# Sparse rows scattered to their tokens' places by GpSimd, and summed from plain loads

## The chip, the cores and the metric

The kernel runs on one core of one Trainium2 chip. The metric is the device time of one execution in microseconds (us); lower is better. Engines are called as the profile calls them: PE (TensorE), DVE (VectorE), ACT (ScalarE), POOL (GpSimd), and SP (SyncE), which here only issues DMAs.

## What is computed

The reference, cut to what matters: `x` is 8 x 512 tokens of 256 words in float32, taken as 4096 tokens.

```python
x = x + 0.5 * ffn(layernorm(x))       # "f1" below
x = x + attn(layernorm(x))            # a recurrence over 512 steps; adds its own input too
x = x + 0.5 * ffn(layernorm(x))       # "f2" below

def ffn(x):                           # x: 4096 x 256
    shared = (silu(x @ sw1) * (x @ sw3)) @ sw2
    rw, sel = top_k(x @ router_w.T + experts_bias, 2)   # 2 of 8 experts for each token
    cw = softmax(rw)
    moe = sum over the two chosen experts of cw * ((silu(x @ w1[e]) * (x @ w3[e])) @ w2[e])
    return moe + shared
```

## The kernel before, in words

The program is `ffn` (f1), `attention`, `ffn` (f2), each a block in which every engine has its own instruction list; at a block's end all engines meet. Work is ordered by hand: the lists, and semaphores that one engine counts up and another waits for.

In `ffn` the tokens are worked on in **items** of 256. There are 16 shared items (all tokens, the shared expert) and 39 sparse items (`SPARSE`): the router's choices are sorted into 8192 pairs of token and expert, each expert's share rounded up to whole items, which makes 39 x 256 = 9984 **slots**, some of them unused. An item is, on PE, 48 matmuls up (L458), 24 down (L473) and 8 transposes of the next item's rows (L383); DVE and ACT form the gated hidden rows between them (L870, L872, L878 on DVE, L651, L658 on ACT). f1 runs 12 shared items, 39 sparse, 4 shared; f2 runs 8, 39 and 8.

The places that the change touches:

- **Which token sits in which slot.** DVE's `slots` gives each token its two slots (`slot_f`, copied to `g.slot` as integers). `tokens_of_slots` on PE multiplies one-hot matrices, 128 matmuls into one 128 x 78 piece of PSUM, so that every slot gets its token's number; `decode` on DVE (L862, L863) turns it into integers `g.tok`, and `tok_ok` lets POOL begin. POOL builds part of the one-hot matrices itself (L371).
- **Sparse rows in.** POOL issues, for each sparse item, two indirect DMAs of 128 rows of 1 KB (L986) from the normalised rows in memory into one of two buffers; the third item and later ones wait until PE has transposed the rows two items back.
- **Sparse rows out.** ACT copies the finished item from PSUM to one of two staging buffers (`y_stage`, L674) and counts `y_sp`; SP stores it with one 256 KB DMA to the slots' own rows in `slot_outputs` (L1021). The staging buffer is free when the store has landed (`y_out`). In f1 SP also saves split weights for f2 (L1031) between these stores, and after the last of them loads the gate weights of `attention` in 19 DMAs of 256 KB into four buffers (L224), each as soon as PE has transposed what was in its buffer.
- **The sums.** When all stores have landed, POOL issues 64 indirect DMAs (L997), for each of 32 token tiles of 128 tokens one for the first and one for the second expert, each 128 rows of 1 KB from the token's slot, into 8 buffers. `combine(t)` on DVE waits for the two and adds both, times their shares, to `x` (L930, two instructions); in f1 it also takes the tile's statistics (L178). DVE does some tiles after each of the last shared items (3 in f1, 4 in f2), the rest at the end; in f1 each of 19 tiles at the end is followed by two instructions of `g.gates.low` (L254), the low halves of the gate weights that PE has transposed (L234).
- **The result.** In f2, SP waits for the last shared item's sum (`y_sh`, L885) and then, for each quarter of the tiles, for its 16 `combine` instructions, and stores it with 8 DMAs of 128 KB (L1049).

## Time and profile before

| | us |
|---|---|
| median of 3 runs (lowest to highest) | 2005.68 (2005.43 to 2009.68) |
| the profiled execution, its own device time | 2009.04 |
| its span, first to last instruction | 2007.3 |
| mean granted TensorE clock | 0.935 of full speed |
| busy: PE, DVE, POOL, ACT | 1629.2, 1408.8, 917.3, 842.6 |

The span runs as f1 up to 668, `attention` up to 1439, f2 up to 2007. The busy shares are means over these three; the two stretches that this change is about are the ends of f1 (575 to 668) and of f2 (1905 to 2007). The profiled execution lies 3.4 us above the median of the runs, so a sum is made against 2009.04 and the difference then taken from 2005.68.

### The profile page before, as it was taken

The page shows a single profiled execution, that of the slowest core. Times are in us where ns is not written, and L with a number is a line of the kernel's source. Part 1 is how long each engine was busy: PE and PEld are TensorE (multiplying, and loading weights), DVE is VectorE, ACT ScalarE, POOL GpSimd, SP SyncE. Part 2 cuts the span into 40 slices and gives each one's busy share as a digit, 9 for nine tenths or more (in the row PEclk, how much of TensorE's full clock was granted, in tenths as well). Part 3 has the DMA queues.
Part 4 walks back from the last instruction along what each step waited for, and adds up shares of the span by engine and source line. Part 5 has one row for each costly group of instructions (what it writes and reads, how often), then busy time and mean ns, then how long its engine had stood idle before and what let it go on. Part 6 is the DMA issues. An engine that isn't in the chain of part 4 may idle for free. (4 is left out here: it accounts for less than half of the span.)

```text
span 2007.3 us, 43396 instructions
## 1 busy us (share of the span) xinstructions
PE 1629.2 (81%) x14384; PEld 1271.8 (63%) x14385; DVE 1408.8 (70%) x4222; ACT 842.6 (42%) x1554; POOL 917.3 (46%) x1293
## 2 busy tenths in 40 slices
PE   2573999999994488888888888885277899999983
PEld 2463899999983345555555555553266799999972
DVE  6564454554468479999999999999768445544474
ACT  4553544444433244444444444442252344444430
POOL 1257422222137467777777777775006322222075
PEclk9996999999995799999999999997569999999997
DMA  9500223222235199898989988998070122222135
GB/s 193 196 1 22 64 79 94 94 94 94 89 98 177 51 232 223 230 229 224 223 226 234 226 222 233 223 225 207 11 271 3 48 63 63 63 63 63 45 101 155
DMA packets 214619, 273.67 MB, mean 136 GB/s; under 512 B 78672, under 2 KB 194128, under 8 KB 210128
## 3 DMA queue, kind: packets, MB, share of 16 engines
q1 hardware_dynamic: 200720, 234.65, 43.9%
q0 software_dynamic: 13760, 37.26, 6.8%
q8 instruction: 76, 1.25, 0.3%
q14 instruction: 63, 0.52, 0.1%
HBM read 149.70 MB, written 122.16 MB: 135 GB/s over the span
## 5 line engine op out<-in xcount | busy, mean ns | idle before, releaser
L458 PE MATMUL psum<-work,expert_weights 128*128 128x256 f16 x5280 | 627.4, 277 | 35.6 <-DVE work L872 29.2
L458 PEld LDWEIGHTS psum<-work,expert_weights 128*128 (+1 forms) x5280 | 522.9, 99 | 107.4 <-issue 18.3
L1194 PE MATMUL psum<-gate_weights,work 128*128 128x272 f16 (+1 forms) x3840 | 481.2, 270 | 10.2 <-POOL work L1433 6.9
L1194 PEld LDWEIGHTS psum<-gate_weights,work 128*128 128x128 f16 x3840 | 314.6, 98 | 124.3 <-issue 66.7
L986 POOL DMA_INDIRECT work<-token_rows,tokens_of_slots x156 | 147.7, 947 | 469.1 <-PE psum L383 442.2
L870 DVE SCALAR_TENSOR_TENSOR work<-work,psum 128x512 f32<-128x512 f32 x220 | 150.9, 686 | 290.5 <-ACT work L651 290.3
L473 PE MATMUL psum<-expert_weights,work 128*128 (+1 forms) x2640 | 328.3, 275 | 8.0 <-DVE work L878 8.0
L473 PEld LDWEIGHTS psum<-expert_weights,work 128*128 128x128 f16 x2640 | 255.4, 99 | 38.6 <-issue 7.7
L658 ACT ACTIVATE work<-work 128x512 f16<-128x512 f32 x220 | 138.5, 630 | 336.6 <-DVE work L872 336.6
L878 DVE TENSOR_TENSOR work<-work 128x512 f16<-128x512 f32 x220 | 159.2, 724 | 166.7 <-ACT work L658 166.7
L1342 ACT ACTIVATE expert_weights<-psum 128x544 f32<-128x544 f32 x256 | 159.8, 624 | 202.0 <-PE psum L1227 202.0
L1495 DVE TENSOR_REDUCE work<-psum 128x16 bf16<-128x272 f32 x512 | 219.9, 430 | 27.8 <-PE psum L1194 27.8
L1554 DVE TENSOR_REDUCE psum<-expert_weights 128x16 f32<-128x272 f32 x512 | 227.2, 444 | 16.7
L651 ACT ACTIVATE work<-psum 128x512 f32<-128x512 f32 x220 | 130.7, 594 | 228.9 <-PE psum L458 228.9
L1411 POOL TENSOR_TENSOR work<-expert_weights 128x512 f32<-128x512 f32 x128 | 169.4, 1324 | 100.8 <-ACT expert_weights L1342 100.8
L1549 DVE TENSOR_TENSOR expert_weights<-expert_weights,psum 128x256 f32<-128x256 f32 x512 | 209.3, 409 | 4.2 <-DMA expert_weights<-gates 4.1
L1414 POOL TENSOR_TENSOR work<-work 128x256 f32<-128x256 f32 (+2 forms) x384 | 183.8, 479 | 30.1
L997 POOL DMA_INDIRECT work<-slot_outputs,slots_of_tokens x128 | 125.5, 981 | 121.3 <-DMA slot_outputs<-gate_weights 80.7
L872 DVE SCALAR_TENSOR_TENSOR work<-work,psum 128x512 f32<-128x512 f32 x220 | 151.0, 687 | 7.6
L1347 ACT ACTIVATE work<-psum 32x128 bf16<-32x128 bf16 x256 | 67.8, 265 | 197.3 <-PE psum L1221 197.2
L1221 PE MATMUL psum<-work 128*32 128x128 bf16 x256 | 58.8, 230 | 91.8 <-DVE work L1495 91.8
L1221 PEld LDWEIGHTS psum<-work 128*32 128x32 bf16 x256 | 23.7, 92 | 163.9 <-DVE work L1495 161.2
(153 smaller groups left out, 1633.7 us busy)
## 6 DMA issues: line engine op xcount, KB each, us to landing
gates<-expert_weights SPq DMA_DIRECT2D x128, 576.0 KB, 6.5
expert_weights<-gates SPq DMA_DIRECT2D x128, 576.0 KB, 7.5
slot_outputs<-gate_weights SPq DMA_DIRECT2D x78, 256.0 KB, 2.1
expert_weights<-in_w SPq DMA_DIRECT2D x18, 512.0 KB, 10.8
split_weights<-expert_weights SPq DMA_DIRECT2D x18, 512.0 KB, 2.8
expert_weights<-split_weights SPq DMA_DIRECT2D x1, 9216.0 KB, 37.1
token_rows<-gate_weights SPq DMA_DIRECT2D x2, 4096.0 KB, 15.1
expert_weights<-in_W_a SPq DMA_DIRECT2D x17, 256.0 KB, 4.2
```

The costliest lines, as they stand in the source:

```text
L458: last = pe.matmul(ps[:, h, c * ITEM:(c + 1) * ITEM], g.wf[:, bass.ds(wbase + off, P)], xt[par][:, lx, k], start=(i == 0), stop=(i == 5))
L473: last = pe.matmul(yp[:, par, s * D:(s + 1) * D], hb[2 * par + h][:, lh, c, s * P:(s + 1) * P], g.wf[:, bass.ds(wbase + off, D)], start=(h ...
L870: dve.scalar_tensor_tensor(out=hid[h], in0=hid[h], scalar=1.0, in1=gp[:, h], op0=ALU.add, op1=ALU.mult).then_inc(s_ok, 1)
L872: dve.scalar_tensor_tensor(out=hid[h], in0=hid[h], scalar=AS / (2 * WS * WS), in1=up_[:, h], op0=ALU.mult, op1=ALU.mult).then_inc(hid_ok, 1)
L878: dve.tensor_tensor(hb[2 * par + h][:, 1].rearrange("p c t -> p (c t)"), hid[h], hb[2 * par + h][:, 0].rearrange("p c t -> p (c t)"), ALU. ...
L1194: last = pe.matmul(out, left[:, l, k], right[r][:, k], start=(i == 0), stop=(i == 5))
L1342: act.activation(gate[par][:, 2 * j:2 * j + 2, 0:GATE], lp[r][:, :, 0:GATE], ACT.Exp, scale=1.0 / WS).then_inc(ex_ok, 1)
L1411: pool.tensor_tensor(t4, e[:, :, :, 1:9], e[:, :, :, 9:17], ALU.add).then_inc(tr, 1)
L1414: pool.tensor_tensor(tree[:, :, 0:wd], tree[:, :, 0:wd], tree[:, :, wd:2 * wd], ALU.add).then_inc(tr, 1)
L1495: dve.tensor_reduce(mx[r][:, h % 2 * M:h % 2 * M + M], lp[r][:, h % 2, 0:GATE].rearrange("p (i j) -> p i j", j=M + 1), AX.X, ALU.max).then ...
L1549: dve.tensor_tensor(rows[:, :, 1:], rows[:, :, 1:], prev.unsqueeze(1).broadcast_to((P, M, M)), ALU.mult).then_inc(sc, 1)
L1554: dve.tensor_reduce(dots, rows, AX.X, ALU.add).then_inc(sc, 1)
```

## The change

Every slot now also gets a **place**: the row of its token and rank in a memory tensor laid out as (first or second expert, token), followed by spare rows for unused slots. To find it, `tokens_of_slots` writes first and second choices to two 128 x 78 pieces of PSUM instead of one, the token numbers are shifted so that none is zero, and `decode` forms token (`g.tok`) and place (`g.place`) from the two. `g.slot` is gone.

ACT's staged item is no longer stored by SP: POOL scatters it with two indirect DMAs of 128 rows to those places (`scatter`, L1007 of the changed kernel), between its gathers, which run five items ahead. A staging buffer is free when both have landed. The 64 gathers of the sums are gone; SP loads for each tile both rows of every token with one 256 KB DMA (L1062) into one of four buffers, and in f2 stores each quarter of the result between these loads. In f1 the 19 loads of gate weights move from SP to POOL, and the saves of split weights on SP wait for `y_sp` alone.

```diff
-GATHERS = 8
+FETCHES = 4
+GATHER_AHEAD = 5
...
+        pool.iota(g.iota_i[:, c + TILES + P:c + TILES + P + SLOT_TILES], pattern=[[P, SLOT_TILES]],
+                  base=2 * BATCH * TIME - BATCH * TIME // 2, channel_multiplier=1).then_inc(self.made, 1)
...
-        dve.tensor_copy(g.token, g.iota_i[:, c:c + TILES])
+        dve.tensor_copy(g.ms, g.iota_i[:, c:c + TILES]).then_inc(self.token_raw, 1)
...
+        dve.tensor_copy(g.unused, g.iota_i[:, c + TILES + P:c + TILES + P + SLOT_TILES])
+        dve.wait_ge(self.token_raw, 1)
+        dve.scalar_tensor_tensor(out=g.token, in0=g.ms, scalar=0.0, in1=g.ms, op0=ALU.is_ge, op1=ALU.add)
...
             def first_free(nh):
-                return 16 * nh
+                return 32 * nh
...
-                then(dve.tensor_copy(g.slot, slot_f))
...
             def decode():
                 dve.wait_ge(inv_ok, PAIRS // CHUNK)
-                then(dve.tensor_scalar(token_f, rp[:, 0:SLOT_TILES], BATCH * TIME / 2.0, None, ALU.add))
+                by_first, by_second = rp[:, 0:SLOT_TILES], rp[:, SLOT_TILES:2 * SLOT_TILES]
+                then(dve.tensor_copy(place, by_first))
+                then(dve.tensor_tensor(owner, place, by_second, ALU.add))
+                then(dve.scalar_tensor_tensor(out=behind, in0=owner, scalar=0.0, in1=owner, op0=ALU.is_gt, op1=ALU.subtract))
+                then(dve.tensor_scalar(token_f, behind, -1.0, BATCH * TIME / 2.0, ALU.mult, ALU.add))
                 then(dve.tensor_copy(g.tok, token_f))
                 dve.engine_nop().then_inc(tok_ok, 1)
+
+                then(dve.scalar_tensor_tensor(out=behind, in0=owner, scalar=0.0, in1=g.unused, op0=ALU.is_equal, op1=ALU.mult))
+                then(dve.tensor_scalar(place, by_second, 0.0, float(BATCH * TIME), ALU.not_equal, ALU.mult))
+                then(dve.tensor_tensor(place, place, token_f, ALU.add))
+                then(dve.tensor_tensor(place, place, behind, ALU.add))
+                then(dve.tensor_copy(g.place, place))
+                dve.engine_nop().then_inc(pos_ok, 1)
...
             def combine(t):
+                r = t % FETCHES
+                dve.wait_ge(gat_in[r], 16 * (t // FETCHES + fetched_earlier) + 16)
...
-            for n in range(SPARSE):
+            def gather(n):
...
-            pool.wait_ge(y_out[0], 16 * (SPARSE // 2 + 1))
-            pool.wait_ge(y_out[1], 16 * (SPARSE // 2))
-            for t in range(TILES):
-                for k in range(2):
-                    n = 2 * t + k
-                    r = n % GATHERS
-                    if n >= GATHERS:
-                        pool.wait_ge(added, n - GATHERS + 1)
-                    pool.indirect_dma_start(gat[r], None, g.outs,
-                                            bass.IndirectOffsetOnAxis(ap=g.slot[:, k * TILES + t:k * TILES + t + 1], axis=0)
-                                            ).then_inc(gat_in[r], 16)
+            def scatter(n):
+                pool.wait_ge(y_sp, n + 1)
+                for s in range(2):
+                    c = 2 * n + s
+                    pool.indirect_dma_start(g.outs, bass.IndirectOffsetOnAxis(ap=g.place[:, c:c + 1], axis=0),
+                                            yst[n % 2][:, s * D:(s + 1) * D], None).then_inc(y_out[n % 2], 16)
+
+            for n in range(GATHER_AHEAD):
+                gather(n)
+            pool.wait_ge(pos_ok, 1)
+            for n in range(SPARSE):
+                if n + GATHER_AHEAD < SPARSE:
+                    gather(n + GATHER_AHEAD)
+                scatter(n)
+            if first:
+                pool.wait_ge(w_saved, 16 * SAVES)
+                pool.wait_ge(dn_done, 2 * (early + SPARSE))
+                for n in range(len(g.gates.groups)):
+                    g.gates.load(pool, n)
...
+            sp.wait_ge(y_out[0], scatters[0])
+            sp.wait_ge(y_out[1], scatters[1])
+            results = g.outs[0:2 * BATCH * TIME].rearrange("(k t p) d -> p t k d", k=2, p=P)
+            for t in range(TILES):
+                if t >= FETCHES:
+                    sp.wait_ge(added, 2 * (t - FETCHES) + 2)
+                sp.dma_start(gat[t % FETCHES].rearrange("p (k d) -> p k d", k=2), results[:, t]).then_inc(gat_in[t % FETCHES], 16)
+                if final and t % ROUND == FETCHES - 1 and t >= ROUND:
+                    store_result(t // ROUND - 1)
             if final:
-
-                sp.wait_ge(y_sh, SHARED)
...
+                store_result(TILES // ROUND - 1)
```

`store_result(r)` waits for the r-th quarter of the sums (`y_sh` and `added`) and issues its 8 stores.

How the instructions lie now, at three places. **POOL in f1**, from the last split of expert weights on; before:

```order
L67 TENSOR_TENSOR expert_weights<-work,expert_weights 128x1024
L67 TENSOR_TENSOR expert_weights<-gate_weights,expert_weights 128x1024
L986 DMA work<-token_rows,tokens_of_slots 128x256 x78
L997 DMA work<-slot_outputs,slots_of_tokens 128x256 x64
L267 UNCONDITIONAL_BRANCH
```

The same list with the change, its end from the last gather on (ahead of it, after 12 gathers, two scatters and two gathers take turns):

```order
L1007 DMA expert_outputs<-gate_weights,places_of_slots 18176x256 x2
L1000 DMA work<-token_rows,tokens_of_slots 128x256 x2
L1007 DMA expert_outputs<-gate_weights,places_of_slots 18176x256 x12
L231 DMA expert_weights<-in_W_a 128x2x256 x17
L231 DMA expert_weights<-in_W_v 128x2x256
L231 DMA expert_weights<-in_W_out 128x2x256
L274 UNCONDITIONAL_BRANCH
```

78 scatters have come between the 78 gathers, the 64 gathers of the sums have gone, and the gate loads stand in their place.

**SP in f2**, from the load of the saved weights on; before (the rows between the branches are a loop):

```order
L1016 DMA expert_weights<-split_weights 128x2x18432
L1025 UNCONDITIONAL_BRANCH
L1025 ISA
L1021 ISA
L1021 DMA slot_outputs<-gate_weights 128x2x256
L1020 REGISTER_ALU
L1021 ISA
L1021 DMA slot_outputs<-gate_weights 128x2x256
L1025 REGISTER_ALU
L1025 COMPARE_AND_BRANCH
L1021 DMA slot_outputs<-gate_weights 128x2x256 x3
L1049 DMA out<-x_tokens 16x8x256 x32
```

With the change:

```order
L1038 DMA expert_weights<-split_weights 128x2x18432
L1062 DMA work<-expert_outputs 128x2x256 x12
L1053 DMA out<-x_tokens 16x8x256 x8
L1062 DMA work<-expert_outputs 128x2x256 x8
L1053 DMA out<-x_tokens 16x8x256 x8
L1062 DMA work<-expert_outputs 128x2x256 x8
L1053 DMA out<-x_tokens 16x8x256 x8
L1062 DMA work<-expert_outputs 128x2x256 x4
L1053 DMA out<-x_tokens 16x8x256 x8
```

The item stores are gone, and three quarters of the result are stored between the loads of the sums.

**DVE in f2 at `decode`**; before, and then with the change:

```order
L885 SCALAR_TENSOR_TENSOR x_tokens<-psum,x_tokens 128x512
L862 TENSOR_SCALAR gate_weights<-psum 128x78
L863 CAST tokens_of_slots<-gate_weights 128x78
L864 ISA
L870 SCALAR_TENSOR_TENSOR work<-work,psum 128x512
```

```order
L868 COPY work<-psum 128x78
L869 TENSOR_TENSOR work<-work,psum 128x78
L870 SCALAR_TENSOR_TENSOR work<-work 128x78
L871 TENSOR_SCALAR gate_weights<-work 128x78
L872 CAST tokens_of_slots<-gate_weights 128x78
L873 ISA
L875 SCALAR_TENSOR_TENSOR work<-work,places_of_unused_slots 128x78
L876 TENSOR_SCALAR work<-psum 128x78
L877 TENSOR_TENSOR work<-work,gate_weights 128x78
L878 TENSOR_TENSOR work<-work 128x78
L879 CAST places_of_slots<-work 128x78
L880 ISA
```

Five instructions instead of two stand ahead of `tok_ok` (the first ISA row), and five more follow.

## Rows read from the trace of the kernel before

**Rows 1.** Timeline of POOL, end of f2: start, duration, instruction [idle before, releaser].
```profile
1908.03 0.94 POOL L997 DMA_INDIRECT work<-slot_outputs,slots_of_tokens  x1 [40.34 <-DMA slot_outputs<-gate_weights]
...
1988.97 0.94 POOL L997 DMA_INDIRECT work<-slot_outputs,slots_of_tokens  x1 [0.30 <-issue]
```

**Rows 2.** Timeline of DVE, end of f2.
```profile
1914.67 2.45 DVE L930 SCALAR_TENSOR_TENSOR x_tokens<-work,expert_shares,x_tokens 128x256 f32<-128x256 f32 x5
...
1941.43 0.68 DVE L870 SCALAR_TENSOR_TENSOR work<-work,psum 128x512 f32<-128x512 f32 x1
...
1947.45 4.02 DVE L930 SCALAR_TENSOR_TENSOR x_tokens<-work,expert_shares,x_tokens 128x256 f32<-128x256 f32 x8
1951.39 0.68 DVE L870 SCALAR_TENSOR_TENSOR work<-work,psum 128x512 f32<-128x512 f32 x1
...
1992.86 0.48 DVE L930 SCALAR_TENSOR_TENSOR x_tokens<-work,expert_shares,x_tokens 128x256 f32<-128x256 f32 x1 [0.71 <-DMA work<-slot_outputs,slots_of_tokens]
```

**Rows 3.** Line L1049, the result's stores: ns min/median/max, first and last start.
```profile
L1049 SPq DMA_DIRECT2D out<-x_tokens x32: 343/656/1093, 1982.6 to 2004.1; - x32
...
DMA to landing us min/median/max: 2.6/2.9/4.0
```

**Rows 4.** Timeline of DVE, end of f1.
```profile
606.90 0.43 DVE L178 BATCH_NORM_STATS2 stats<-x_tokens 128x6 f32<-128x256 f32 x1
...
608.34 0.43 DVE L178 BATCH_NORM_STATS2 stats<-x_tokens 128x6 f32<-128x256 f32 x1
...
612.97 0.88 DVE L254 SCALAR_TENSOR_TENSOR gate_weights<-psum,scaled_norm_weights,gate_weights 128x256 f16<-128x256 f32 x2 [0.74 <-ACT gate_weights L246]
...
615.20 0.86 DVE L254 SCALAR_TENSOR_TENSOR gate_weights<-psum,scaled_norm_weights,gate_weights 128x256 f16<-128x256 f32 x2
...
664.95 0.43 DVE L178 BATCH_NORM_STATS2 stats<-x_tokens 128x6 f32<-128x256 f32 x1
```

**Rows 5.** Timelines of ACT and of PE, late sparse items of f2.
```profile
1880.19 0.58 ACT L674 ACTIVATE gate_weights<-psum 128x512 f32<-128x512 f32 x1
...
1896.80 0.58 ACT L674 ACTIVATE gate_weights<-psum 128x512 f32<-128x512 f32 x1
...
1881.23 0.61 PE L383 MATMUL psum<-identity,work 128*128 128x128 f16 x8
```

**Rows 6.** Line L986, the sparse gathers of both ffns: ns min/median/max.
```profile
L986 POOL DMA_INDIRECT work<-token_rows,tokens_of_slots x156: 940/945/1079, 229.9 to 1866.7; - x156
```

**Rows 7.** Page, part 6: DMA issues, KB each, median us from issue to landing.
```profile
slot_outputs<-gate_weights SPq DMA_DIRECT2D x78, 256.0 KB, 2.1
...
work<-token_rows,tokens_of_slots POOLq DMA_INDIRECT x156, 2.8
...
router_bias<-in_bias POOLq DMA_DIRECT2D x1, 4.0 KB, 9.2
```

**Rows 8.** Line L224, gate loads of 256 KB by SP, end of f1.
```profile
DMA to landing us min/median/max: 2.7/4.0/5.1
```

**Rows 9.** Window: length; busy PE, PEld, DVE, ACT, POOL; PEclk, DMA share, GB/s.
```profile
612.00:640.00 28.00, 16.02 (x67) 11.50 (x66) 24.75 (x60) 14.10 (x34) 21.30 (x22) 0.56 0.79 244
```

**Rows 10.** Timelines of DVE and POOL at `decode`: f2, then f1, then the program's start.
```profile
1560.64 0.24 DVE L862 TENSOR_SCALAR gate_weights<-psum 128x78 f32<-128x78 f32 x1 [1.90 <-PE psum L429]
1560.91 0.20 DVE L863 CAST tokens_of_slots<-gate_weights 128x78 uint32<-128x78 f32 x1
1561.45 1.03 POOL L986 DMA_INDIRECT work<-token_rows,tokens_of_slots  x1 [2.19 <-DVEq L864]
...
1564.90 0.69 DVE L870 SCALAR_TENSOR_TENSOR work<-work,psum 128x512 f32<-128x512 f32 x1 [3.79 <-ACT work L651]
...
198.14 0.69 DVE L870 SCALAR_TENSOR_TENSOR work<-work,psum 128x512 f32<-128x512 f32 x1 [3.09 <-ACT work L651]
...
18.31 0.20 DVE L192 RECIPROCAL rstd<-std 128x8 f32<-128x8 f32 x1 [1.18 <-ACT std L589]
```

**Rows 11.** Timeline of PE, end of f1: transposes of one group of gate weights.
```profile
637.11 1.09 PE L234 MATMUL psum<-identity,expert_weights 128*128 128x128 f32 x4 [1.16 <-DVE gate_weights L254]
```

More of the change, by code:

```diff
@@ L41 @@
 CHUNK = 16
+SAVES = (SPARSE - 3) // 2
 BY_VECTOR = 4
@@ L334, in ffn @@
         gat_in = g.gat_in
-        def gathers_with(r):
-            return len(range(r, PAIRS, GATHERS))
+        fetched_earlier = 0 if first else TILES // FETCHES
+        scatters = [2 * 16 * len(range(r, SPARSE, 2)) for r in range(2)]
         piece = [w[:, 0:PART], g.late[:, 8192:8192 + PART]]
@@ L362, in ffn @@
         token_f = g.late[:, 9472:9472 + SLOT_TILES]
+        owner, behind, place = (w[:, 3072 + n * SLOT_TILES:3072 + (n + 1) * SLOT_TILES] for n in range(3))
         rounds = [(r, r + ROUND) for r in range(0, TILES, ROUND)] if first else [(0, TILES)]
```

75 lines of the change are left out of this document (29 added, 46 removed).

## The prediction, made before the changed kernel ran

> **What bounds the kernel now.** I read the page first: the chain that ended last is PE work through the sparse items, but its last pieces, at the end of f2, are POOL's L997 and the transfers it starts. So I went to the timelines of POOL, DVE and SP at the two ends of an ffn, where the change works.
>
> At the end of f2 POOL issues 64 gathers from 1908.03 to 1988.97, one each (1988.97 - 1908.03) / 63 = 1.28 us: 0.94 busy, 0.30 between two [rows 1]. That is 2.57 per tile, two gathers each. DVE has its own pace beside it: a shared item with four tiles of sums takes 1951.39 - 1941.43 = 9.96 where no transfer was late, 4.02 of it for the eight sums [rows 2]. POOL needs 10.3 for four tiles, so DVE runs into POOL again and again, and at the end it has nothing else left: the last sum starts at 1992.86, released by a gather [rows 2]. All 32 stores of the result begin after 1982.6, when the last shared item has been added, 656 ns apart in the median, the last at 2004.1, landing 2.9 after its issue [rows 3].
>
> At the end of f1 DVE is nearer to its own limit: with the gate weights' low halves a tile takes 615.20 - 612.97 = 2.23, without them 608.34 - 606.90 = 1.44, less than POOL's 2.57; its last statistics end at 664.95 + 0.43 = 665.38 [rows 4].
>
> In between, a sparse item takes (1896.80 - 1880.19) / 2 = 8.30, set by PE, which the chain follows through all of them [rows 5], and POOL is busy for two gathers of 0.95 of it [rows 6].
>
> **The change, part by part, in us of the profiled execution.**
>
> *End of f2, up to the last sum.* The staged copy of the last sparse item starts one item after 1896.80, at 1905.1, and ends at 1905.7 [rows 5]. Now POOL scatters it: two issues at 1.25 (0.95 + 0.30). A scatter is not in the trace; its issue is taken as a gather's [rows 6], its landing as between the store's 2.1 and the gather's 2.8 [rows 7], and I take 2.8, since it comes from the same queue. That gives 1905.8 + 1.25 + 2.8 = 1909.9. SP then loads. A 256 KB load of 1 KB rows by SP took 2.7 to 5.1, median 4.0 [rows 8]; with 4.0 the first tile is there at 1914.0, before DVE asks at 1914.67 [rows 2]. The next ones come 1.05 apart at the 244 GB/s that a stretch of both kinds of transfer reached [rows 9], and DVE takes 4.02 / 4 = 1.0 per tile. The first four tiles end at 1918.7, six more items at 9.96 at 1978.4. A load starts when DVE has done the tile four before, and has 9.0 until its tile is wanted, so 4.0 is hidden; even behind eight stores (8 x 0.656 = 5.2) it would be 0.2 late. Only the last four tiles follow at once, after the last shared sum: tile 28 waits for a load issued at 1975.4, landing 1979.5; the last lands at 1982.5 and is added at 1983.5, against 1992.86 + 0.48 = 1993.34: **-9.8**.
>
> *End of f2, the stores.* 24 of the 32 now go between the sums. The last eight: 0.2 to start, 7 x 0.656 = 4.6, landing 2.9, and 0.3 as before from there to the span's end (2004.1 + 2.9 = 2007.0 against 2007.3) [rows 3]. 1983.5 + 8.0 = 1991.5 instead of 2007.3; of the 15.8 together, **-6.0** is the stores'. With 343 ns and 2.6 it is 5.5 instead of 8.0; with 1093 ns and 4.0, 12.2.
>
> *End of f1.* The loads start as far after the staged copy as in f2, where they come in time, so I count nothing there. From the first low half at 612.97 on DVE works at its own pace: the 19th begins 18 x 2.23 later, at 653.1, and ends at 653.9, and four tiles of 1.44 bring it to 659.7 instead of 665.38 [rows 4]: **-5.7**. POOL's pace goes, DVE's own work is next. The lower bound is 0 (below, with the gate loads).
>
> *`decode` and the start.* In f2, POOL's first gather waits for `decode` and PE for that gather [rows 10], so the three more instructions ahead of `tok_ok` count whole: 1560.91 - 1560.64 = 0.27 each, 0.8; the cast to `g.slot` that is gone gives back 0.2: **+0.6**. All eight more take 8 x 0.27 = 2.2, inside DVE's next idle times of 3.79 (f2) and 3.09 (f1) [rows 10]; without that cover they would cost 1.4 more each time. In f1 `tok_ok` has room, POOL still splits weights then. At the start DVE gets two more instructions and a wait, about 0.5, inside 1.18 of waiting for ACT [rows 10]; uncovered, +0.5.
>
> *Sparse items.* The store leaves SP, where it waited for nothing but the copy. On POOL an item now has four issues, 4 x 1.25 = 5.0 of 8.30, which PE's pace covers [rows 5, 6]. In order: PE's transposes at 1881.23 free a buffer, two gathers go from 1882.1 to 1884.6, two scatters to 1887.1, landing by 1888.7. Their buffer is wanted for the copy at 1896.80, 8 later; before, the store had landed some 6 earlier. The gathers keep their place ahead of the scatters: a gather five items ahead waits for the transposes, a scatter for the copy before that, both in the same item. I count **0**. POOL's price from which this breaks is in the rival below.
>
> Sum: -9.8 - 6.0 - 5.7 + 0.6 = **-20.9**: 2009.04 becomes 1988.1. The profiled execution lies 3.4 above the median of the runs; from 2005.68 the median becomes **1984.8**.
>
> **The rivals.**
>
> *The gate loads become f1's bound.* They move to POOL's queue, where a plain load of only 4 KB took 9.2 to land at the crowded start [rows 7], against 4.0 on SP [rows 8]. Four buffers are each held for one landing and one group's transposes of 1.09 [rows 11], so a group comes every (L + 1.1) / 4, which is over DVE's 2.23 from L = 7.8. At 9.2 it is 2.58, 19 x 0.35 = 6.6 lost, more than the 5.7: 1984.8 + 6.6 = 1991.4. Against it: DMA share was 0.79 at 244 GB/s in that stretch [rows 9], nothing more is moved there now, and POOL's gathers land in 2.8 [rows 7]. The Trainium skill ("DMA: Bandwidth & Descriptors", Issuing engine by pattern) names the Sync engine for simple loads and calls that path generally faster; the first-byte figures there, about 1 us against 0.6, would add 0.4 to L by that page, an estimate, which moves nothing while L stays under 7.8. 10 in 100.
>
> *POOL becomes the sparse items' bound, slower.* If each of POOL's issues waits for DVE's instructions beside it, four issues no longer fit: (8.30 - 5.0) / 4 = 0.82 more for each is the point from which it decides. In the trace the longest sparse gather took 1.079, 0.13 over the median [rows 6], so the rows speak against it. Were it 0.90, 78 items would pay 4 x 0.08 = 0.3 each, 25 in all, and the gain is gone: 2010; at 1.4, 2.3 each: 2165. The Trainium skill ("SBUF — State Buffer", SBUF: two separate sides) has a rule that speaks against this change: descriptors of DMAs issued from POOL can't be written while a DVE instruction in a two-port mode holds a shared port pair, and one of 620 ns took about 3100 ns that way. The 156 sparse gathers here agree only so far that none came near it. 5 in 100.
>
> *It does nothing.* If the loads, reading rows that were just written one by one, took as long as the gathers' pace allows, over 9.0 for each, DVE would wait as before and f2's stores alone would be won, perhaps lost again to the waits: within 0.2% of 2005.68. No SP load of this size landed later than 5.1 [rows 8]. 3 in 100.
>
> **How the numbers follow.** The forecast has 82 in 100. Its own range: from landings of 2.7, store pitch 343 ns and landing 2.6 and DVE alone setting the last sum, at 1983.0 (f2 -18.8, f1 -5.7, +0.6: 1981.8) to landings of 5.1 (+1.1), store pitch 1093 ns with landing 4.0 (+4.2) and `decode` and the start uncovered (+1.9): 1992. The first rival's 1991.4 lies at its edge. The range is 1981 to 1992; the two last cases, 8 in 100, lie outside, and I leave some 8 for sizes beyond the rows. 0.2% is about what a measurement of this kernel tells from no change: under 2001.7 is faster, over 2009.7 slower. Faster: 82 + 10 = 92; same 3; slower 5.
>
> **What would show it.** Right: POOL's scatters at about 0.95 and landed in under 3; PE's sparse items still 8.30 apart; f2's shared items 9.96 with no wait for loads; DVE's f1 tiles at 2.23 and 1.44; 24 stores issued before the last shared sum; the last sum some 8 before the span's end. Wrong: ACT's staged copy waiting for scatters, POOL without idle time in the sparse items, PE waiting for gate loads in f1 with DVE behind it, or DVE waiting for `expert_outputs` in the middle of f2's shared items.

## The result, and the profile after

The changed kernel takes 1980.67 us in the median of four runs (1978.72 to 1982.95), the kernel before 2006.89 in four runs beside it (2005.43 to 2009.68): a ratio of 0.9868, 95% interval 0.9851 to 0.9885, so 26.2 us less. The forecast was 1984.8, in a range of 1981 to 1992. The direction and the mechanism held; the median lies 4.1 under the forecast and just under the range.

The profiled executions are 1981.81 (span 1980.1) and 2009.04 (span 2007.3). In what follows, the *tail* of an ffn is what DVE does from the first shared item's result on that it adds to `x` behind the sparse items (the *first add*), and a *burst* is a run of sums one behind another. Cut at the same places of the program, the two spans differ so:

| stretch | before | after | difference | forecast |
|---|---|---|---|---|
| start to the first add of a shared item in f1's tail | 584.40 | 581.43 | -3.0 | 0 |
| from there to the end of f1's last statistics | 80.98 | 73.34 | -7.6 | -5.7 |
| from there to the first add in f2's tail | 1248.69 | 1250.39 | +1.7 | +0.6 |
| from there to the end of the last sum | 79.27 | 67.30 | -12.0 | -9.8 |
| from there to the span's end | 13.96 | 7.64 | -6.3 | -6.0 |
| sum | | | -27.2 | -20.9 |

DVE's timeline at the end of f2, the answer to [rows 2] (start, duration, instruction, in brackets the idle time before it and its releaser; x8 is a run of eight):

```profile
1905.16 0.69 DVE L901 SCALAR_TENSOR_TENSOR x_tokens<-psum,x_tokens 128x512 f32<-128x512 f32 x1
1905.76 3.75 DVE L944 SCALAR_TENSOR_TENSOR x_tokens<-work,expert_shares,x_tokens 128x256 f32<-128x256 f32 x8
1909.42 0.68 DVE L886 SCALAR_TENSOR_TENSOR work<-work,psum 128x512 f32<-128x512 f32 x1
...
1919.10 0.68 DVE L886 SCALAR_TENSOR_TENSOR work<-work,psum 128x512 f32<-128x512 f32 x1
...
1967.49 0.68 DVE L901 SCALAR_TENSOR_TENSOR x_tokens<-psum,x_tokens 128x512 f32<-128x512 f32 x1
1968.38 1.92 DVE L944 SCALAR_TENSOR_TENSOR x_tokens<-work,expert_shares,x_tokens 128x256 f32<-128x256 f32 x4 [0.21 <-DMA work<-expert_outputs]
1970.54 1.92 DVE L944 SCALAR_TENSOR_TENSOR x_tokens<-work,expert_shares,x_tokens 128x256 f32<-128x256 f32 x4 [0.24 <-DMA work<-expert_outputs]
```

No sum of f2 waits for a load before the last shared item; a shared item with its four tiles takes 1919.10 - 1909.42 = 9.68 instead of 9.96, its eight sums 3.75 instead of 4.02. Only the last four tiles wait, 0.21 and 0.24, and the last sum ends at 1970.54 + 1.92 = 1972.46. At the end of f1, the answer to [rows 4]:

```profile
581.43 0.68 DVE L901 SCALAR_TENSOR_TENSOR x_tokens<-psum,x_tokens 128x512 f32<-128x512 f32 x1
...
584.21 1.00 DVE L944 SCALAR_TENSOR_TENSOR x_tokens<-work,expert_shares,x_tokens 128x256 f32<-128x256 f32 x2 [0.72 <-DMA work<-expert_outputs]
...
609.84 0.88 DVE L261 SCALAR_TENSOR_TENSOR gate_weights<-psum,scaled_norm_weights,gate_weights 128x256 f16<-128x256 f32 x2 [0.60 <-ACT gate_weights L253]
...
612.00 0.86 DVE L261 SCALAR_TENSOR_TENSOR gate_weights<-psum,scaled_norm_weights,gate_weights 128x256 f16<-128x256 f32 x2
...
650.24 0.43 DVE L185 BATCH_NORM_STATS2 stats<-x_tokens 128x6 f32<-128x256 f32 x1
...
651.61 0.43 DVE L185 BATCH_NORM_STATS2 stats<-x_tokens 128x6 f32<-128x256 f32 x1
...
654.34 0.43 DVE L185 BATCH_NORM_STATS2 stats<-x_tokens 128x6 f32<-128x256 f32 x1
```

A tile with low halves takes 612.00 - 609.84 = 2.16 (2.15 in most), without them 651.61 - 650.24 = 1.37; before 2.23 and 1.44. One load is late, that of the tail's second tile, by 0.72. The gate loads on GpSimd never hold DVE up. In the sparse items GpSimd now issues four times, in 5.1 from the start of the first to the end of the last, and then stands idle for 3.2 until the next item; ACT's staged copies are 8.30 apart as before. First POOL's timeline, then ACT's:

```profile
383.34 0.98 POOL L1000 DMA_INDIRECT work<-token_rows,tokens_of_slots  x1 [3.23 <-PE psum L388]
384.63 0.96 POOL L1000 DMA_INDIRECT work<-token_rows,tokens_of_slots  x1 [0.30 <-issue]
385.90 1.22 POOL L1007 DMA_INDIRECT expert_outputs<-gate_weights,places_of_slots  x1 [0.30 <-issue]
387.43 0.99 POOL L1007 DMA_INDIRECT expert_outputs<-gate_weights,places_of_slots  x1 [0.30 <-issue]
```

```profile
381.42 0.58 ACT L680 ACTIVATE gate_weights<-psum 128x512 f32<-128x512 f32 x1
...
389.72 0.58 ACT L680 ACTIVATE gate_weights<-psum 128x512 f32<-128x512 f32 x1
```

The scatters' own line (ns min/median/max) with their landings, and then the page's part 6 on the sums' loads, which landed in 3.1 in the median where the forecast took 4.0:

```profile
L1007 POOL DMA_INDIRECT expert_outputs<-gate_weights,places_of_slots x156: 970/989/1228, 261.7 to 1898.2; - x156
...
DMA to landing us min/median/max: 2.4/2.4/3.6
```

```profile
work<-expert_outputs SPq DMA_DIRECT2D x64, 256.0 KB, 3.1
```

SP's queue at the end of f2: 24 stores lie between the loads, the last eight start 0.08 after the last sum and take 4.82 to issue, the answer to [rows 3]:

```profile
1958.38 6.43 SPq L1053 DMA_DIRECT2D out<-x_tokens  x8
...
1972.54 4.82 SPq L1053 DMA_DIRECT2D out<-x_tokens  x8
```

**What is not the change's.** The first 3.0 us come from the start, where the code of the two kernels does nearly the same. Some 1.7 of them are the clock at PE's first sparse item: its transposes wait for the first gather, and part of what follows ran at a lower clock in the run of before. The window that holds it (length; busy PE, PEld, DVE, ACT, POOL; granted clock, DMA share, GB/s), in before and after:

```profile
232.00:240.00 8.00, 6.02 (x45) 4.58 (x43) 3.30 (x6) 2.66 (x4) 4.10 (x5) 0.79 0.31 90
```

```profile
232.00:240.00 8.00, 7.07 (x69) 6.39 (x70) 4.24 (x7) 2.56 (x4) 3.23 (x4) 1.00 0.29 78
```

Inside the first window the granted clock was 0.50 from 236 to 238, the lower of TensorE's two levels (1.2 of 2.4 GHz), and 1.00 again from 238 to 240. One variant of after (e7 below) fell in the same way, to 0.79 over this window. PE's idle time just ahead of these transposes was 1.98 in before and 1.92 in e7; in the twelve other profiled runs, variants of before among them, it was 1.80 to 1.91, and the clock stayed at 1.00. With the lower clock the two items' transposes lie 244.21 - 234.23 = 9.98 apart in before (e7: 245.42 - 235.43 = 9.99), without it 8.31. The other 1.3 of the 3.0 have no explanation here. In thirteen profiled runs (both kernels and all experiments but the threefold scatter) f1's first add came between 579.55 and 585.61, at 581.31 in a variant of the kernel before and at 585.61 in one of the kernel after. So this is a difference between two executions, not between two kernels. Between the tails the same runs spread from 1247.9 to 1250.6; the three of the kind of before have 1248.6 in the mean, the ten others 1249.9, so that about 1 of the +1.7 may be the change's. The tails themselves repeat to about 1 us where GpSimd does not pace them, and are what the experiments look at.

### The profile page after: what moved, and what is told of

The parts are those of the page before. It is cut to its first block and busy times, and to the rows that moved or that the text cites. A ratio compares the mean times of both kernels' runs of the same rounds, so it can differ in the third digit from the quotient of the medians.

```text
span 1980.1 us, 43135 instructions
## 1 busy us (share of the span) xinstructions
PE 1630.3 (82%) x14384; PEld 1272.2 (64%) x14385; DVE 1412.5 (71%) x4238; ACT 842.2 (43%) x1554; POOL 979.1 (49%) x1341
## 5 line engine op out<-in xcount | busy, mean ns | idle before, releaser
L1000 POOL DMA_INDIRECT work<-token_rows,tokens_of_slots x156 | 151.8, 973 | 278.7 <-PE psum L388 250.8
L1007 POOL DMA_INDIRECT expert_outputs<-gate_weights,places_of_slots x156 | 169.2, 1085 | 97.1 <-ACT gate_weights L680 52.6
```

Source lines behind the costliest of these rows:

```text
L1007: pool.indirect_dma_start(g.outs, bass.IndirectOffsetOnAxis(ap=g.place[:, c:c + 1], axis=0), yst[n % 2][:, s * D:(s + 1) * D], None).then_ ...
```

## Experiments

**Why DVE's sums became shorter.** The forecast's largest miss is in DVE's pace, which the change was not thought to touch. What changed near the sums: the second sum of a tile waited for its own gather and for the first sum, and now for the first sum alone; and GpSimd no longer issues beside them. The order of DVE's instructions with the semaphores that each waits for shows it, at f2's last tile, before and then after:

```
L930 SCALAR_TENSOR_TENSOR x_tokens<-work,expert_shares,x_tokens 128x256 [waits gat_in6]
L930 SCALAR_TENSOR_TENSOR x_tokens<-work,expert_shares,x_tokens 128x256 [waits f2_added,gat_in7]
```

```
L944 SCALAR_TENSOR_TENSOR x_tokens<-work,expert_shares,x_tokens 128x256 [waits gat_in3]
L944 SCALAR_TENSOR_TENSOR x_tokens<-work,expert_shares,x_tokens 128x256 [waits f2_added]
```

*e1, a second wait in the kernel after, behind the first.*

```diff
                     if k == 1:
                         dve.wait_ge(added, 2 * t + 1)
+                        dve.wait_ge(gat_in[r], 16 * (t // FETCHES + fetched_earlier) + 16)
```

> The changed kernel, with one more wait in every combine: the second of a tile's two sums waits for the tile's load again, which has long been counted, beside its wait for the first sum. Nothing else is added. Theory A (DVE's sums became shorter because the second of two waits on one instruction is gone): a burst of four tiles in f2 goes from 3.75 back to 4.0 us, a shared item from 9.68 to 9.95, a tile in f1 with low halves from 2.15 to 2.22; 64 tiles at 0.07 are +4.3 in all, about 1985. Rival B (they became shorter because GpSimd no longer issues indirect DMAs beside them) and rival C (because the buffers lie elsewhere): 3.75, 9.68 and 2.15 stay, 1980.7 +- 1.5.

Measured: 1981.1 (1978.78 to 1983.78), bursts 3.75, f1's tiles 2.15. Theory A as I had put it is refuted: a second wait alone costs nothing.

*e2, GpSimd busy beside the sums.*

```diff
...
+            if final:
+                pool.wait_ge(dn_done, 2 * (early + SPARSE))
+                for n in range(48):
+                    pool.indirect_dma_start(other[:, n * D:(n + 1) * D], None, g.xn_dram,
+                                            bass.IndirectOffsetOnAxis(ap=g.tok[:, n:n + 1], axis=0)).then_inc(beside, 16)
+                pool.wait_ge(beside, 16 * 48)
```

> The changed kernel, with 48 more gathers of 128 rows of 1 KB that nothing needs, issued by GpSimd back to back after the last sparse item of f2, beside the sums, into weights that are no longer read. Theory A (DVE's pace was the second wait): a shared item of f2 stays at 9.68 and a burst of four tiles at 3.75 as long as the loads come in time; the 48 issues at 1.28 run from 1905 to 1966. Loads may land later than 3.1 us with 6 MB more on the way; a ring of four buffers hides up to 9. Total 1980.7 to 1983. Rival B (GpSimd's issues beside DVE lengthen its sums): bursts go back to 4.0 and items to 9.95, +2 us or more.

Measured: 1980.91 (1978.06 to 1981.89). POOL issues without a break from 1898 to 1960; DVE's bursts beside it take 3.74 to 3.81, so the 4.02 of before does not come back. Rival B is refuted as the cause.

```profile
1914.65 0.94 POOL L1023 DMA_INDIRECT expert_weights<-token_rows,tokens_of_slots  x1 [0.30 <-issue]
```

```profile
1904.37 3.74 DVE L947 SCALAR_TENSOR_TENSOR x_tokens<-work,expert_shares,x_tokens 128x256 f32<-128x256 f32 x8
...
1914.04 3.81 DVE L947 SCALAR_TENSOR_TENSOR x_tokens<-work,expert_shares,x_tokens 128x256 f32<-128x256 f32 x8
```

*e5, one wait in the kernel before.* Both gathers of a tile count up one semaphore, for which the first sum waits.

```diff
-                    earlier = n // GATHERS + (0 if first else gathers_with(r))
-                    dve.wait_ge(gat_in[r], 16 * earlier + 16)
+                    if k == 0:
+                        earlier = t // 4 + (0 if first else TILES // 4)
+                        dve.wait_ge(gat_in[t % 4], 32 * earlier + 32)
...
-                                            ).then_inc(gat_in[r], 16)
+                                            ).then_inc(gat_in[t % 4], 16)
```

> The kernel before, with its gathers counted by tile: both gathers of a tile count up one semaphore, and only the first of the tile's two sums waits for it, so that the second has one wait (for the first sum) instead of two. GpSimd still issues 64 gathers beside DVE. Theory A (the second wait costs 0.07 per tile): where no gather is late, a burst of four tiles in f2 goes from 4.02 to 3.75 and a tile of f1 with low halves from 2.23 to 2.15. The time hardly moves, 2005 to 2008, since GpSimd's pace of 2.57 per tile sets both tails. Rival B (GpSimd's issues beside DVE make the sums longer): 4.02 and 2.23 stay.

Measured: 2008.76, ratio to before 1.0011 (1.0001 to 1.002). With the gathers still there, runs of six sums take 2.90 (3.04 before) and f1's tiles 2.15 where no gather is late; a pair is 1.00 instead of 1.07. So it is a wait, not the gathers; and alone it gains nothing, since GpSimd's pace sets both tails: the last sums wait for their gather as before. If anything it is slower, by 0.1%: two sums instead of one now stand behind the last gather.

```profile
1924.98 2.90 DVE L931 SCALAR_TENSOR_TENSOR x_tokens<-work,expert_shares,x_tokens 128x256 f32<-128x256 f32 x6
...
1991.29 1.01 DVE L931 SCALAR_TENSOR_TENSOR x_tokens<-work,expert_shares,x_tokens 128x256 f32<-128x256 f32 x2 [1.41 <-DMA work<-slot_outputs,slots_of_tokens]
```

*e8, the second wait ahead of the first.* The line added in e1 stands one line higher, ahead of the wait for `added`, as in the kernel before.

> The changed kernel, with the second sum of each tile waiting for the tile's load once more, as in the first experiment, but this wait now stands ahead of the wait for the first sum and not behind it, in the order that the kernel before has. Theory A1 (two waits on one instruction cost 0.07 where the one for the first sum stands last): a burst of four tiles in f2 goes from 3.75 to 4.0, a tile of f1 with low halves from 2.15 to 2.22, +4 in all. Theory A2 (a second wait costs only when it is on a semaphore of its own, for a load of its own): 3.75 and 2.15, as in the first experiment.

Measured (one run, which lies among those of the kernel after, so that the timeline has to tell): 1982.2, bursts 4.03, f1's pairs 1.06, f1's tail 74.4 long and f2's 68.9 from the first add to the last sum, against 72.3 to 73.3 and 66.7 to 67.3 in the five profiled runs of the kernel after and of e1, e2, e3 and e7. e1, then e8:

```profile
1903.91 3.75 DVE L945 SCALAR_TENSOR_TENSOR x_tokens<-work,expert_shares,x_tokens 128x256 f32<-128x256 f32 x8
```

```profile
1904.52 4.03 DVE L945 SCALAR_TENSOR_TENSOR x_tokens<-work,expert_shares,x_tokens 128x256 f32<-128x256 f32 x8
```

*e9, the waits of before on SP's loads.* On top of e7 (below), f2's loads are split.

```diff
...
                 for k in range(2):
+                    if final and k == 1:
+                        dve.wait_ge(g.gates.raw_in[r], 16 * (len(range(r, len(g.gates.groups), 4)) + t // FETCHES + 1))
...
+                if final:
+                    for k, counted in enumerate((gat_in, g.gates.raw_in)):
+                        sp.dma_start(gat[t % FETCHES][:, k * D:(k + 1) * D], results[:, t, k]).then_inc(counted[t % FETCHES], 16)
```

> The changed kernel with the gate loads on SP's queue (as in the run before), and in f2 alone every 256 KB load split into two of 128 KB, each with its own semaphore, for which the first and the second sum wait, ahead of the wait for the first sum: the waits of the kernel before, with SP's loads instead of GpSimd's gathers. Theories A1 and A2: bursts in f2 4.0, items 9.95, last sum 68.7 after the tail's first add; f1's tiles, left as they are, 2.15. Rival B (what made the sums slower was the gathers, not the waits): bursts in f2 stay at 3.75.

Measured (one run): 1982.72; f2's bursts 4.03, items 1915.00 - 1905.05 = 9.95, f1's pairs, left alone, 0.99 to 1.00.

```profile
1905.05 4.03 DVE L946 SCALAR_TENSOR_TENSOR x_tokens<-work,expert_shares,x_tokens 128x256 f32<-128x256 f32 x8
...
1915.00 4.03 DVE L946 SCALAR_TENSOR_TENSOR x_tokens<-work,expert_shares,x_tokens 128x256 f32<-128x256 f32 x8
```

e1 and e8 differ by the order of two lines that wait for the same two things. What the order does can be seen in the chain of DVE's work through a burst (start, duration, what), in before and then in e8:

```profile
1947.53 0.40 DVE x_tokens L930
...
1947.96 0.02 DVEq L929
...
1948.04 0.89 DVE x_tokens L930 x2
```

```profile
1905.01 0.03 issue
1905.04 0.02 DVEq L944
1905.06 0.06 issue
1905.11 0.89 DVE x_tokens L945 x2
```

DVEq is DVE's sequencer, which hands the instructions out. Its piece at L929 (L944 in e8) is an instruction of its own, an EVENT_SEMAPHORE. Its line is that of the wait that was written last, here the one for the first sum (`added`). So it passes only when the first sum has ended, and the second sum starts 0.03 + 0.02 + 0.06 = 0.11 after that end, where the chain of the kernel after, which has no such instruction, shows 0.02 to 0.03. e1 has as many of them (64, of 21 ns each), but there the wait written last is the one for the load, long met, and the chain through the same burst of e1 has none of them:

```profile
L944 DVEq EVENT_SEMAPHORE  x64: 21/21/21, 581.7 to 1969.0; - x64
```

So the price is that of the wait for the instruction just before, once it stands on an instruction of its own: (4.03 - 3.75) / 4 = 0.07 for each tile in f2 and 2.22 - 2.15 = 0.07 in f1. Written first of the two it stays on the sum, and the second wait is free. In e8 the two tails are 1.6 and 2.0 longer than in e1, 3.6 of the 4 expected. Rival C, other buffers, is out as well: e1, e8 and e9 have the buffers of the kernel after, e5 those of before. The Trainium skill ("Perfetto Trace Analysis", Identifying Dependency Chains) says that instructions which wait on several engines may get such an instruction ahead of them for the additional conditions; the trace agrees, with 64 of them in before, e1 and e8.

**Sums and stores apart.** *e3: the kernel after with all stores at the end.*

```diff
-                if final and t % ROUND == FETCHES - 1 and t >= ROUND:
-                    store_result(t // ROUND - 1)
             if final:
-                store_result(TILES // ROUND - 1)
+                sp.wait_ge(y_sh, SHARED)
+                for r in range(TILES // ROUND):
+                    store_result(r)
```

> The changed kernel, with all 32 stores of the result at the end, after the last shared item's sum, as the kernel before had them. Theory (stores and sums are two separate gains, 6.3 of the 27.2 us belong to the stores): last sum as in the changed kernel, 67.3 us after the first add of f2's tail, then 14 us to the end of the span instead of 7.6: 1987. Rival (the stores cost the sums something when they go between the loads, or the loads land sooner without them): the last sum comes up to 1 us earlier. Rival (32 stores are issued at a pace that depends on what DVE and the loads do): the time from the last sum to the end lies between 7.6 and 14.

Measured: 1991.31, ratio 0.9926 (0.9909 to 0.9942). The last sum comes 66.8 after the tail's first add, as in the kernel after, but 20.0 pass to the end, not 14: a miss. SP's row says why:

```profile
1967.16 20.99 SPq L1053 DMA_DIRECT2D out<-x_tokens  x32
```

The 32 stores wait for the last shared item's sum, not for the last tile, and need 21 to issue. So it was in the kernel before:

```profile
1982.65 21.89 SPq L1049 DMA_DIRECT2D out<-x_tokens  x32
```

There they were issued without a break, and the last quarter of them, which alone needs the last tile, had its turn after 24 x 21.89 / 32 = 16.4, at about 1999, when the last sum had been done since 1993.34. So the end of the kernel before did not hang on the last sum, although the page's chain ends with it (it ends with an engine's last instruction, and SP's stores are none). It hung on the last shared item's sum and on the stores' issue. That item's sum ends 68.5 after the tail's first add in before and 63.0 in e3, which is 5.5 of the 6.4 that e3 gains in f2; the other 0.9 are an issue of 21.0 instead of 21.9.

*e4: the kernel before with early stores.*

```diff
-                sp.wait_ge(y_sh, SHARED)
                 per_round = ROUND
                 for r in range(TILES // per_round):
+                    sp.wait_ge(y_sh, SHARED // 4 * (r + 1))
```

> The kernel before, with only the stores changed: each quarter of the result is stored as soon as its sums and its shared items are done, on SP's queue, which is otherwise empty there. Theory (the two gains add): the sums stay at GpSimd's pace, last sum about 79 us after the first add of f2's tail, then 7.6 to 8 us to the end instead of 14.0: about 2000.8 against 2006.9, -6.1. Rival (24 stores among the gathers delay them, landing 2.8 becomes longer and DVE waits more): last sum 1 to 3 us later, 2002 to 2004.

Measured: 1997.73, ratio 0.9959 (0.9945 to 0.9974), 7.8 less than before. The last sum comes 77.7 after the tail's first add and the end 7.6 after it: 6.3 are the stores', 1.6 the sums', which in the runs at GpSimd's pace lay between 77.7 and 80.2. The stores among the gathers cost nothing. In f2 the sums' half alone (e3) is worth 93.2 - 86.8 = 6.4, the stores' alone 93.2 - 85.3 = 7.9 (with the 1.6 of GpSimd's pace), both together 93.2 - 74.9 = 18.3: each takes away what hid the other's gain.

**GpSimd's room in the sparse items.** *e6: every scatter twice, and three times,* the copies into tensors that nothing reads.

```diff
                 for s in range(2):
                     c = 2 * n + s
-                    pool.indirect_dma_start(g.outs, ...
+                    for where in [g.outs, *g.twins]:
+                        pool.indirect_dma_start(where, ...
```

> The changed kernel, with every scatter issued twice, the second time into another tensor of memory that nothing reads: GpSimd then has two gathers and four scatters per sparse item, 2 x 1.27 + 4 x (1.09 + 0.30) = 8.1 us of 8.30 by the issue times that the changed kernel showed in its sparse items. Theory (GpSimd's issues are hidden as long as they fit into PE's 8.30): sparse items stay at 8.30, the only cost is two more issues ahead of the sums' first load in each ffn, up to +3 each: 1981 to 1987. Rival (issues grow when there are more of them, or DVE's work beside them holds them up): items of 8.4 to 9.5, +8 to +90 us.

> The changed kernel, with every scatter issued three times, twice into other tensors that nothing reads: two gathers and six scatters per sparse item, 2 x 1.27 + 6 x 1.39 = 10.9 us. Theory (from where its issues no longer fit, GpSimd sets the item): sparse items of 10.4 to 10.9 instead of 8.30, 78 of them: +165 to +205 us, 2145 to 2185. Rival (scatters issued one behind another take the 0.97 us of the last ones of an ffn): 2 x 1.27 + 6 x 1.27 = 10.2, +148. If the items stay under 9, GpSimd's price was mis-read.

Measured (one run each): 1983.69 and 2131.98. ACT's staged copies, with two and with three:

```profile
381.69 0.58 ACT L680 ACTIVATE gate_weights<-psum 128x512 f32<-128x512 f32 x1
389.99 0.58 ACT L680 ACTIVATE gate_weights<-psum 128x512 f32<-128x512 f32 x1
```

```profile
387.38 0.60 ACT L680 ACTIVATE gate_weights<-psum 128x512 f32<-128x512 f32 x1 [4.38 <-DMA twin<-gate_weights,places_of_slots]
397.76 0.60 ACT L680 ACTIVATE gate_weights<-psum 128x512 f32<-128x512 f32 x1 [4.32 <-DMA twin<-gate_weights,places_of_slots]
```

With six issues an item is still 8.30, and POOL's timeline has nothing left in it but the 0.30 between two issues; the one visible cost is f1's tail, 75.4 long. With eight an item is 10.38, and ACT waits 4.4 for the last scatter of two items back to land. The 151 us more lie under the expected 165 and near the rival's 148: one behind another, scatters mostly take 0.97 to 0.99 and not 1.09. But for that GpSimd's price was read rightly: the item is the larger of PE's 8.30 and the sum of the issues, and four of them are far from it.

**The gate loads.** *e7: back on SP, one after each load of the sums from the ninth on.*

```diff
-            if first:
-                pool.wait_ge(w_saved, 16 * SAVES)
-                pool.wait_ge(dn_done, 2 * (early + SPARSE))
-                for n in range(len(g.gates.groups)):
-                    g.gates.load(pool, n)
...
+                if first and 0 <= t - 8 < len(g.gates.groups):
+                    if t == 8:
+                        sp.wait_ge(w_saved, 16 * SAVES)
+                        sp.wait_ge(dn_done, 2 * (early + SPARSE))
+                    g.gates.load(sp, t - 8)
```

> The changed kernel, with the 19 loads of gate weights of f1 back on SP's queue, one after each load of the sums from the ninth on; GpSimd then has nothing to do in f1's tail. Theory (which queue loads them does not matter as long as they land before PE wants them; DVE sets f1's tail): a tile with low halves stays at 2.15, f1's last statistics end 73.3 us after the tail's first add of a shared item, 1980.7 +- 1.5. Rival (GpSimd's DMA issues beside DVE cost DVE something): a tile falls under 2.15. Rival (SP's queue then delays the loads of the sums): DVE waits for loads, 2.2 or more per tile, +1 to +5 us.

Measured: 1980.35 (1976.17 to 1984.38), tiles of 2.15, f1's tail 72.7. The queue makes no difference that these runs show; the move to GpSimd was not needed, and cost nothing.

**What DVE's own list is worth.** *e10: no sum behind the one that it depends on, and sums in DVE's two waits for ACT.*

```diff
+        queue, place_of = [], {}
+        for t in range(TILES + 2):
+            queue += [(0, t)] * (t < TILES) + [(1, t - 1)] * (0 < t <= TILES) + [(2, t - 2)] * (first and t >= 2)
...
                 half(gi, par, 0)
+                sums(gaps[0])
                 hid_low(gi, par, 0)
...
+                in_gaps = (2, 2) if m > 1 else (0, 0)
```

(0, t) and (1, t) are the two sums of tile t, (2, t) its statistics; `sums(n)` issues the next n.

> The changed kernel with DVE's sums in another order: between the two sums of a tile, and between the second and the tile's statistics, stand sums of other tiles (and in f1 half of the gate weights' low halves), so that no instruction waits for the one just ahead of it; and two sums each go into the two places of a shared item where DVE waits 0.70 for ACT. Theory (DVE's own list sets both tails; a sum that follows a sum it does not depend on starts 0.41 after it, one that does 0.51): f1's tiles go from 2.15 to 1.95, f2's shared items from 9.68 to PE's 8.30; f1 -8, f2 -8: about 1965. Rival (the ring of four loads is released later and DVE then waits for loads): items of 8.30 but 1 to 4 us of waits, 1966 to 1970. Rival (PE, ACT and DVE are so linked that an item stays over 9): 1972.

Measured: 1973.77 (1971.4 to 1975.14), ratio 0.9835 (0.9822 to 0.9848): faster than the kernel after, whose interval begins at 0.9851, but by less than half of what was expected. In f2 DVE now gets through an item in 1910.00 - 1902.39 = 7.6. PE does not follow: where it does not wait for DVE, its matmuls at L487 of two items still start 1915.31 - 1907.01 = 8.30 apart, so that 8.30 stays the floor. And then DVE waits for loads, which stand in SP's queue behind the eight stores:

```profile
1902.39 0.68 DVE L894 SCALAR_TENSOR_TENSOR work<-work,psum 128x512 f32<-128x512 f32 x1
...
1910.00 0.68 DVE L894 SCALAR_TENSOR_TENSOR work<-work,psum 128x512 f32<-128x512 f32 x1
...
1916.03 1.26 DVE L967 SCALAR_TENSOR_TENSOR x_tokens<-work,expert_shares,x_tokens 128x256 f32<-128x256 f32 x3
1921.24 0.48 DVE L967 SCALAR_TENSOR_TENSOR x_tokens<-work,expert_shares,x_tokens 128x256 f32<-128x256 f32 x1 [3.95 <-DMA work<-expert_outputs]
...
1960.31 0.48 DVE L967 SCALAR_TENSOR_TENSOR x_tokens<-work,expert_shares,x_tokens 128x256 f32<-128x256 f32 x1 [4.21 <-DMA work<-expert_outputs]
```

```profile
1912.28 4.86 SPq L1072 DMA_DIRECT2D out<-x_tokens  x8
1917.18 14.25 SPq L1081 DMA_DIRECT2D work<-expert_outputs  x8
```

Three such waits of about 4 us eat the whole gain, as the rival of the loads had it, only larger: f2's last sum comes 68.3 after the tail's first add, not earlier than in the kernel after (66.7 to 67.3). The stores that were free there are so no longer. What is won is f1's: its tail is 66.9 long instead of 72.3 to 73.3, with four waits for loads, of 0.4 to 2.0, left in it.

*e11: e10, and four of the last eight stores on ACT's queue.*

```diff
-                for b in range(BATCH):
+                for b in range(BATCH // 2 if r == TILES // ROUND - 1 else BATCH):
...
+            if final:
+                act.wait_ge(y_sh, SHARED)
+                act.wait_ge(added, 2 * TILES)
+                for b in range(BATCH // 2, BATCH):
...
+                    act.dma_start(out[b, ...
```

> The kernel of the run before, and of f2's last eight stores four go on ACT's queue, which has nothing left to do then. Theory (the end is the issue of eight stores by one queue, 0.65 each): 2.6 less from the last sum to the end, 5.0 instead of 7.6; about 1962.5. Rival (the last landing is what counts, or ACT issues more slowly): 0 to 1 less.

Measured: 1972.73 (1971.68 to 1976.86), ratio 0.9839 (0.9826 to 0.9853), not to be told from e10. The last sum is 7.1 before the end, not 5.0: the issue takes 3.1 instead of 4.8, but the stores then take 3.6 (SP's) and 4.1 (ACT's) in the median to land, where the stores of the kernel before took 2.9 [rows 3]; the DMA moves mostly 180 to 320 GB/s meanwhile. Of all kernels here e10 and e11 are the fastest. Stores on a queue of their own would be next; that was not tried.

## Why the prediction was nearly right, and where it failed

- **End of f2, the sums** (forecast -9.8, measured -12.0) and **end of f1** (-5.7, measured -7.6): the mechanism was right, GpSimd's pace went and DVE's own work came next. The step that failed is the size of that work: "DVE takes 4.02 / 4 = 1.0 per tile", "six more items at 9.96", "a tile takes 2.23, without them 1.44". These were read from a kernel in which the second sum has a wait for its own gather, written ahead of the wait for the first sum, and the change removes just that wait; the diff of `combine` showed it and I gave it no price. It is 0.07 for each tile (e8, e9), 64 x 0.07 = 4.5 us, and the two tails miss the forecast by 2.2 + 1.9 = 4.1. It would take the 1984.8 to 1980.3; that this agrees with the median to 0.4 is luck, since runs of one kernel lie 4 apart. With the wait put back in its old place (e8) f2's sums gain 79.3 - 68.9 = 10.4 and f1's tail 81.0 - 74.4 = 6.6, close to the forecast.
- **f2's last eight stores** (-6.0, measured -6.3): the end comes 7.64 after the last sum, where 8.0 was taken. The 656 ns were the length of an issue and not the distance of two, which was (2004.1 - 1982.6) / 31 = 0.69 before; the eight of after need 4.82. As two separate terms, though, sums and stores were wrong. The prediction takes the last sum as what f2's end waits for, but in the kernel before the stores' issue of 21.9 was the bound (e3). Together the two terms come out right, because they were reckoned from end to end; the sums alone would have brought f2 6.4 and not 9.8.
- **`decode`** (+0.6): from its first instruction to GpSimd's first gather in f2 it took 1561.45 - 1560.64 = 0.81 before [rows 10] and 1552.38 - 1550.78 = 1.60 after, so the 0.8 of the three more instructions is there. The stretch from f2's first transposes to its tail's first add was 467.8 to 469.3 long in the three profiled runs of the kind of before and 468.6 to 470.4 in the others, which fits 0.6 and does not settle it.
- **Sparse items** (0): right, by the staged copies above and by e6.
- **The load's landing** of 4.0 was 3.1; in f2 only the last four tiles wait. In f1, where nothing was counted, one load is 0.72 late; that is as much as the ten tiles ahead of the first low half gain by 0.07 each, and the stretch from the first add to that low half is 28.4 instead of 28.6.
- **Rivals.** The gate loads took 4.7 to land, under the 7.8 from which they would decide, and e7 shows that it doesn't matter. The slower rival, GpSimd held up by DVE, decides at 0.82 more per issue. Its mechanism is there (last section) and too small: the scatters' mean is 1.085, 0.12 above the shortest, the longest 1.228. "It does nothing" is out.
- **The range** ended at 1981 because its lower end took DVE's pace with the extra wait as a floor. A duration read from a burst was used as if it were the engine's limit.

## What to carry to other kernels

A pace read from the trace belongs to the waits that stood on those instructions: before using it for the changed kernel, compare the waits of the same instruction in both programs, and of two waits write the one on the neighbour first, the one that is met long before behind it. Terms that end in the same place (here the last sum and the stores) are not a sum: work out the end for each edit alone as well, and ask what the one had been hiding of the other. A chain of the engines' instructions leaves out DMAs that follow the last of them, so look at the queue that issues the result, too. And profiles of one execution each can differ by 3 us for other reasons than the change (1.7 of it the clock here), so cut the two spans at the same marks before attributing anything.

## What the runs showed of the hardware

- Two waits on one DVE instruction: the order counts. The one written last gets an instruction of its own, of 21 ns, on DVE's sequencer. If that is the wait for the neighbour, the second sum starts 0.07 later; if it is one long met, it costs nothing (4.03 against 3.75 for eight sums, e8 and e1).
- A sum that doesn't depend on its neighbour starts about 0.40 after it, one that does 0.51 (in e10 three independent ones take 1.26, in the kernel after a dependent pair 0.99).
- Some GpSimd issues take 1.2 instead of 0.97. In the rows of the sparse items above it is the scatter at 385.90, which starts while DVE's subtraction runs, with both inputs in SBUF. DVE's timeline there:

```profile
385.55 0.69 DVE L894 TENSOR_TENSOR work<-work 128x512 f16<-128x512 f32 x1 [0.77 <-ACT work L664]
```

  All 66 scatters of the kernel after that start while this subtraction runs take 1.21 to 1.23, the other 90 take 0.97 to 1.03. In the two runs of e6 they start at other points of it: with up to 0.15 of it left a scatter takes 0.97 to 1.00 (56 of them), with 0.25 to 0.33 left 1.09 to 1.19 (104), with 0.54 to 0.60 left 1.38 to 1.44 (70). One of the last kind, from the run with two scatters, and the subtraction beside it:

```profile
390.26 1.39 POOL L1008 DMA_INDIRECT twin<-gate_weights,places_of_slots  x1 [0.30 <-issue]
390.12 0.69 DVE L894 TENSOR_TENSOR work<-work 128x512 f16<-128x512 f32 x1 [0.77 <-ACT work L664]
```

  So the issue takes longer by what the subtraction still has to run, less 0.1 to 0.15. The Trainium skill ("SBUF — State Buffer", SBUF: two separate sides) has the ports that DVE and GpSimd share as a lock: whichever starts first holds them for its whole instruction, a DVE instruction with two SBUF inputs only against a GpSimd one that reads SBUF. The trace agrees as far as start and end of the hold-up go; that these ports are what the issue waits for was not tried by a run of its own.
- The granted clock fell to its lower level, 0.50, behind an idle time of PE of 1.98 (before) and of 1.92 (e7), and stayed at 1.00 behind 1.80 to 1.91 in the twelve other profiled runs.
